# Decoder attention on eight cores: products of probabilities and values in pairs of steps, exponential in place

## What was changed

With G = 2, the products of probabilities and values of two steps are made together in every odd step from s = 3 on, into one PV bank of four 128-column parts (two for the products, two for the turned reciprocals). The reciprocals, their spreading by GpSimd, the copy of the turned reciprocals and the scaling into OT are one instruction for two steps each; the two projections come in the even steps, and the last two at the layer's end. PT has three buffers instead of two. The exponential is written over the masked scores Ms, and the tile E is gone; the views of the first and second cross-attention that lay in E lie in PT. The masking of step n now waits for the transposes of step n-2.

```diff
--- before.py
+++ after.py
@@ -32,6 +32,7 @@
 EPS = 1e-5
 EPS2 = 1e-6
 BANKS = 6
+G = 2
 ENTRIES = (0, NL)
 LASTS = (NL - 1, NG - 1)
 
@@ -288,13 +289,12 @@
         V = sb("V", [128, QT, H * HD])
         Ms = sb("Ms", [128, 2, 2, S])
         nmax = sb("nmax", [128, 2, 2])
-        E = sb("E", [128, 2, 2, S])
-        rsum = sb("rsum", [128, 2, 2])
-        rinv = sb("rinv", [128, 2, 2])
-        rx = sb("rx", [128, 2, 2, HD])
-        PT = sb("PT", [128, 2, 2, QT, 128])
-        Rsb = sb("Rsb", [128, 2, 128])
-        OT = sb("OT", [128, 2, 128])
+        rsum = sb("rsum", [128, 2, G, 2])
+        rinv = sb("rinv", [128, 2, G, 2])
+        rx = sb("rx", [128, 2, G, 2, HD])
+        PT = sb("PT", [128, G + 1, 2, QT, 128])
+        Rsb = sb("Rsb", [128, 2, G, 128])
+        OT = sb("OT", [128, 2, G, 128])
 
         kvm = sb("kvm", [128, 512])
         KBD = sb("KBD", [128, NP, 2, SK])
@@ -318,11 +318,11 @@
         rows2_sb = Ms[:, 1, 0, 0:3 * D].rearrange("p (a d) -> p a d", a=3)
         cols0_sb = sb("cols0_sb", [128, 2])
         cols2_sb = sb("cols2_sb", [128, 2])
-        xT = E[:, 0, 0, :]
-        qT1 = E[:, 0, 1, :]
-        aT1 = E[:, 1, 0, :]
-        kT1 = E[:, 1, 1, 0:SK]
-        v1 = E[0:SK, 1, 1, 128:128 + D]
+        xT = PT[:, 1, 0, :, :].rearrange("p a q -> p (a q)")
+        qT1 = PT[:, 1, 1, :, :].rearrange("p a q -> p (a q)")
+        aT1 = PT[:, 2, 0, :, :].rearrange("p a q -> p (a q)")
+        kT1 = PT[:, 2, 1, 0, 0:SK]
+        v1 = PT[0:SK, 2, 1, 1, :]
         s1 = XB[:, 0:QT, :]
         p1 = XB[:, QT:2 * QT, :]
         p1T = PT[0:SK, 0, 0, :, :].rearrange("p a q -> p (a q)")
@@ -504,15 +504,16 @@
                     add_bias(("T0", g, t), first_sb[:, g // NL, :])
 
             def step(g, s, n, own, fills):
-                if 1 <= s <= own:
-
-                    m = n - 1
-                    pool.wait_ge(rinv_ready, m + 1)
-                    if m >= 2:
-                        pool.wait_ge(r_turned, m - 1)
+                if 1 <= s <= own and s % G == 0:
+
+                    k = n // G - 1
+                    pool.wait_ge(rinv_ready, k + 1)
+                    if k >= 2:
+                        pool.wait_ge(r_turned, k - 1)
                     pool.sem_inc(pool_passed, 1)
-                    pool.tensor_copy(rx[:, m % 2, :, :], rinv[:, m % 2, :].unsqueeze(2).to_broadcast([128, 2, HD])
-                                     ).then_inc(rx_ready, 1)
+                    pool.tensor_copy(rx[:, k % 2, :, :, :].rearrange("p a h d -> p (a h) d"),
+                                     rinv[:, k % 2, :, :].rearrange("p a h -> p (a h)").unsqueeze(2)
+                                     .to_broadcast([128, 2 * G, HD])).then_inc(rx_ready, 1)
 
                 early, late = statistics_of(g, s)
                 for name in early:
@@ -747,20 +748,21 @@
 
                         dve.wait_ge(scored[h], n + 1)
                         if n >= 2:
-                            dve.wait_ge(expd[h], n - 1)
+                            dve.wait_ge(turned[h], n - 1)
                         dve.sem_inc(dve_passed, 1)
                         dve.tensor_tensor_reduce(Ms[:, n % 2, h, :], SC[h][:, :], cap[:, s // NP, :], -SCALE,
                                                  3.0e38, ALU.add, ALU.min,
                                                  nmax[:, n % 2, h:h + 1]).then_inc(capped[h], 1)
+                if 1 <= s <= own and s % G == 0:
+
+                    k = n // G - 1
+                    for h in range(2):
+                        dve.wait_ge(expd[h], n)
+                    if k >= 2:
+                        dve.wait_ge(rx_ready, k - 1)
+                    dve.sem_inc(dve_passed, 1)
+                    dve.reciprocal(rinv[:, k % 2, :, :], rsum[:, k % 2, :, :]).then_inc(rinv_ready, 1)
                 if 1 <= s <= own:
-
-                    m = n - 1
-                    for h in range(2):
-                        dve.wait_ge(expd[h], m + 1)
-                    if m >= 2:
-                        dve.wait_ge(rx_ready, m - 1)
-                    dve.sem_inc(dve_passed, 1)
-                    dve.reciprocal(rinv[:, m % 2, :], rsum[:, m % 2, :]).then_inc(rinv_ready, 1)
 
                     for name in left(g, s - 1, fills):
                         take(name)
@@ -776,9 +778,9 @@
                 if 1 <= s <= own:
                     m = n - 1
                     dve.wait_ge(turned[1], m + 1)
-                    if m >= 2:
-                        dve.wait_ge(pv_done, m - 1)
-                    dve.tensor_copy(PT[:, m % 2, 1, :, :].rearrange("p a q -> p (a q)"), TR[1][:, :]).then_inc(pt_ready[1], 1)
+                    if m > G:
+                        dve.wait_ge(pv_done, (m - G - 1) // G + 1)
+                    dve.tensor_copy(PT[:, m % (G + 1), 1, :, :].rearrange("p a q -> p (a q)"), TR[1][:, :]).then_inc(pt_ready[1], 1)
                 early, _ = statistics_of(g, s)
                 for name in early:
                     tile_sums(name, newest(name))
@@ -789,15 +791,15 @@
                     take(name)
                 for name in early:
                     variance(name)
-                if 2 <= s <= own + 1:
-                    m = n - 2
-                    dve.wait_ge(pv_done, m + 1)
-                    dve.wait_ge(r_copied, m + 1)
-                    if m >= 2:
-                        dve.wait_ge(projected, m - 1)
+                if 2 <= s <= own + 1 and (s - 1) % G == 0:
+                    k = (n - 1) // G - 1
+                    dve.wait_ge(pv_done, k + 1)
+                    dve.wait_ge(r_copied, k + 1)
+                    if k >= 2:
+                        dve.wait_ge(projected, G * (k - 1))
                     dve.sem_inc(dve_passed, 1)
-                    dve.tensor_tensor(OT[:, m % 2, :], PV[:, 0:128], Rsb[:, m % 2, :],
-                                      ALU.mult).then_inc(ot_ready, 1)
+                    dve.tensor_tensor(OT[:, k % 2, :, :].rearrange("p a q -> p (a q)"), PV[:, 0:G * 128],
+                                      Rsb[:, k % 2, :, :].rearrange("p a q -> p (a q)"), ALU.mult).then_inc(ot_ready, 1)
                 if s >= own:
                     if s == projected_step(g, tiles_of(g) - 1):
                         add_projected(g, tiles_of(g) - 1)
@@ -879,7 +881,7 @@
                 if kind == "V":
                     _, g, t, i = name
                     if g:
-                        act.wait_ge(pv_done, 4 * NP * g)
+                        act.wait_ge(pv_done, 4 * NP * g // G)
                     act.activation(V[:, t, 512 * i:512 * i + 512], Xf[:, :], ACT.Copy).then_inc(read_done(name), 1)
                 if kind == "CP":
                     act.activation(PX[:, :, :].rearrange("p a q -> p (a q)"), Xf[:, :], ACT.Copy).then_inc(read_done(name), 1)
@@ -909,12 +911,11 @@
 
             def exponentials(h, n):
                 act.wait_ge(capped[h], n + 1)
-                if n >= 2:
-                    act.wait_ge(turned[h], n - 1)
-                    act.wait_ge(rinv_ready, n - 1)
-                act.activation(E[:, n % 2, h, :], Ms[:, n % 2, h, :], ACT.Exp, scale=-1.0,
+                if n >= 2 * G:
+                    act.wait_ge(rinv_ready, n // G - 1)
+                act.activation(Ms[:, n % 2, h, :], Ms[:, n % 2, h, :], ACT.Exp, scale=-1.0,
                                bias=nmax[:, n % 2, h:h + 1],
-                               accum_out=rsum[:, n % 2, h:h + 1]).then_inc(expd[h], 1)
+                               accum_out=rsum[:, n // G % 2, n % G, h:h + 1]).then_inc(expd[h], 1)
 
             def step(g, s, n, own, fills):
                 if s < own:
@@ -923,19 +924,20 @@
                 if 1 <= s <= own:
                     m = n - 1
                     act.wait_ge(turned[0], m + 1)
-                    if m >= 2:
-                        act.wait_ge(pv_done, m - 1)
-                    act.activation(PT[:, m % 2, 0, :, :].rearrange("p a q -> p (a q)"), TR[0][:, :],
+                    if m > G:
+                        act.wait_ge(pv_done, (m - G - 1) // G + 1)
+                    act.activation(PT[:, m % (G + 1), 0, :, :].rearrange("p a q -> p (a q)"), TR[0][:, :],
                                    ACT.Copy).then_inc(pt_ready[0], 1)
                 for name in prompt(g, s, fills):
                     take(name)
-                if 2 <= s <= own + 1:
-
-                    m = n - 2
-                    act.wait_ge(pv_done, m + 1)
-                    if m >= 2:
-                        act.wait_ge(ot_ready, m - 1)
-                    act.activation(Rsb[:, m % 2, :], PV[:, 128:256], ACT.Copy).then_inc(r_copied, 1)
+                if 2 <= s <= own + 1 and (s - 1) % G == 0:
+
+                    k = (n - 1) // G - 1
+                    act.wait_ge(pv_done, k + 1)
+                    if k >= 2:
+                        act.wait_ge(ot_ready, k - 1)
+                    act.activation(Rsb[:, k % 2, :, :].rearrange("p a q -> p (a q)"), PV[:, 256:256 + G * 128],
```

(57 more changed lines are left out.)

## What the kernel has to compute

```python
def _mha(s, t, kv_w, q_w, o_w, o_b, mask):
    kv = s @ kv_w
    k, v = jnp.split(kv, 2, axis=-1)
    q = t @ q_w
    k, v, q = (_heads(k), _heads(v), _heads(q))          # 16 heads of 64
    scores = jnp.einsum('bhqd,bhkd->bhqk', q, k) * D ** (-0.5)
    scores = jnp.where(mask[:, None] == 0, jnp.float32(-1000000000.0), scores)
    attn = jax.nn.softmax(scores, axis=-1)
    o = jnp.einsum('bhqk,bhkd->bhqd', attn, v)
    o = o.transpose(0, 2, 1, 3).reshape(t.shape[0], t.shape[1], H * D)
    return o @ o_w + o_b

def step(t, p):
    tn = _ln(t, norm_g, norm_b)
    t = _mha(tn, tn, skv, sq, sow, sob, tgt_mask) + t     # 512 x 512 scores a head
    tn = _ln(t, norm_g, norm_b)
    t = _mha(src, tn, ckv, cq, cow, cob, src_mask) + t    # 32 context tokens
    tn = _ln(t, pg, pb)
    return t + (jax.nn.relu(tn @ w1 + b1) @ w2 + b2)
```

## Where the time went without the edit

| what | value |
|---|---|
| time, median of 3 runs | 1982.41 us (1982.02 to 1982.5) |
| span of the profiled execution, slowest core | 1980.2 us |
| spans of the eight cores | 1977.6 to 1980.2 us |
| TensorE matmul (PE) busy | 1863.0 us, 94% |
| TensorE weight load (PEld) busy | 1499.1 us, 76% |
| VectorE (DVE) busy | 1392.2 us, 70% |
| ScalarE (ACT) busy | 1299.0 us, 66% |
| GpSimd (POOL) busy | 335.9 us, 17% |
| mean granted TensorE clock | 0.980 to 0.981 |

### Profiler output for the unedited kernel

One profiled execution on the slowest core, in us unless ns is written; L12 is line 12 of the kernel. 1 busy time (PEld: TensorE's weight loads), 2 busy tenths in 40 slices (PEclk: granted clock), 3 DMA queues, 4 the chain that ended last, 5 costly groups with the idle time before them and its releaser, 6 DMA issues. The chain is left out here.

```text
span 1980.2 us, 46128 instructions; the slowest of 8 cores (1977.6 to 1980.2 us)
## 1 busy us (share of the span) xinstructions
PE 1863.0 (94%) x14957; PEld 1499.1 (76%) x14957; DVE 1392.2 (70%) x3908; ACT 1299.0 (66%) x3292; POOL 335.9 (17%) x846
## 2 busy tenths in 40 slices
PE   6999999999999999999976999999999999999996
PEld 3787788688778778868864887788688778778865
DVE  3687688578668768857854687688578678768854
ACT  2776676667667667766743776677577667667753
POOL 1022112102201211210211022112112202211210
PEclk9999999999999999999986999999999999999997
DMA  4200020020030002000030200120020020012000
GB/s 136 86 1 2 16 87 1 16 87 1 1 99 4 2 16 86 2 16 1 2 93 15 86 2 1 37 65 2 16 87 2 14 88 2 1 34 69 1 16 2
DMA packets 17720, 64.17 MB, mean 32 GB/s; under 512 B 4048, under 2 KB 6992, under 8 KB 13648
## 3 DMA queue, kind: packets, MB, share of 16 engines
q1 hardware_dynamic: 17488, 61.22, 10.1%
HBM read 61.15 MB, written 0.07 MB: 31 GB/s over the span
## 5 line engine op out<-in xcount | busy, mean ns | idle before, releaser
L915 ACT ACTIVATE E<-Ms,nmax 128x512 f32<-128x512 f32 x720 | 514.9, 716 | 359.0 <-DVE nmax L752 358.9
L752 DVE CUSTOM_DVE_ANT_0 Ms<-SC,cap 128x512 f32<-128x512 f32 x720 | 468.9, 688 | 92.2 <-PE SC L1117 87.6
L1150 PE MATMUL PV<-PT,V 128*64 128x128 f32 x5760 | 393.9, 279 | 0.0
L1130 PE MATMUL TR<-ident,E 128*128 128x128 f32 x2880 | 373.4, 273 | 0.8 <-ACT PT L928 0.2
L1130 PEld LDWEIGHTS TR<-ident,E 128*128 128x128 f32 x2880 | 331.4, 141 | 38.2 <-issue 20.0
L1150 PEld LDWEIGHTS PV<-PT,V 128*64 128x64 f32 x5760 | 307.0, 136 | 59.2 <-issue 56.6
L1116 PE MATMUL SC<-Kl,Z 128*128 128x512 f32 x720 | 321.6, 447 | 19.1 <-DVE Kl L692 19.1
L514 POOL COPY rx<-rinv 128x128 f32<-128x128 f32 x360 | 105.9, 294 | 1112.4 <-DVE rinv L763 1103.8
L781 DVE COPY PT<-TR 128x512 f32<-128x512 f32 x360 | 247.9, 688 | 66.0 <-PE TR L1130 61.3
L1117 PE MATMUL SC<-Kh,Z 128*128 128x512 f32 x720 | 283.6, 394 | 0.0
L928 ACT ACTIVATE PT<-TR 128x512 f32<-128x512 f32 x360 | 211.1, 586 | 12.1 <-PE TR L1130 8.2
(11 more groups left out here) (167 smaller groups left out, 2508.0 us busy)
## 6 DMA issues: line engine op xcount, KB each, us to landing
wk_sb<-wk SPq DMA_DIRECT2D x12, 1024.0 KB, 7.3
cqo_sb<-cqo SPq DMA_DIRECT2D x12, 1024.0 KB, 13.6
wv_sb<-wv SPq DMA_DIRECT2D x12, 512.0 KB, 9.2
ckv_sb<-ckv SPq DMA_DIRECT2D x12, 512.0 KB, 11.6
wq_sb<-wq SPq DMA_DIRECT2D x12, 512.0 KB, 13.2
wo_sb<-wo SPq DMA_DIRECT2D x12, 512.0 KB, 13.9
ffw_sb<-ffw SPq DMA_DIRECT2D x12, 512.0 KB, 3.2
rows_sb<-rows SPq DMA_DIRECT2D x12, 192.0 KB, 3.2
```

The costliest lines, as they stand in the source:

```text
L752: dve.tensor_tensor_reduce(Ms[:, n % 2, h, :], SC[h][:, :], cap[:, s // NP, :], -SCALE, 3.0e38, ALU.add, ALU.min, nmax[:, n % 2, h:h + 1]) ...
L915: act.activation(E[:, n % 2, h, :], Ms[:, n % 2, h, :], ACT.Exp, scale=-1.0, bias=nmax[:, n % 2, h:h + 1], accum_out=rsum[:, n % 2, h:h + ...
L1130: mm = pe.transpose(TR[h][:, c * 128:c * 128 + 128], E[:, m % 2, h, c * 128:c * 128 + 128], ident[:, :])
L1150: mm = pe.matmul(PV[HD * h:HD * h + HD, 0:128], V[:, c, pm * 128 + HD * h:pm * 128 + HD * h + HD], PT[:, m % 2, h, c, :], start=(c == 0), ...
```

## Expected

The prediction took TensorE to bound the kernel where the change acts, busy for 94% of the span. Its sum was 1982 - 45 + 23 + 8 = 1968 us, with 1938 to 2000 us as the range.

## Timing with the edit

The kernel now needs 0.9% less time.

| | before | changed |
|---|---|---|
| time, median | 1982.43 us (1982.02 to 1982.5, 4 runs) | 1965.3 us (1962.99 to 1965.97, 4 runs) |
| span of the profiled execution | 1980.2 us | 1961.2 us (time of that execution 1962.99 us) |
| first score product of the loop starts at | 53.66 us | 49.80 us |

Some executions ran longer at a lower granted clock, and they are left out of every time here. The ratio is 0.991, 95% interval 0.990 to 0.992: 17.1 us faster. The profiled execution of the changed kernel is 2.3 us under its median, and 3.9 us of the 19.0 us between the two spans lie ahead of the loop, where TensorE's wait for a load was 5.37 us in the one trace and 2.56 in the other. The loop itself is shorter by the rest, 15 us.

What follows compares the result with a forecast made beforehand.

Steps and rivals of the forecast that it cites:

- a gain of 45 us on TensorE: Attention steps: each pair of steps saves one passage in and one out, 0.25 us; 180 pairs give 45 us.
- 23 us of waits in the shortened steps: Short steps: transposes wait for ScalarE's copy of the ones before; 2 us of stalls a layer, 23 us in all.
- 8 us at the layers' ends: At a layer's end the last products come two steps together behind the last copies: an estimated 8 us.
- the passage in: From turned reciprocals to the first 64-column product: 0.20 us by starts against 0.11 us between transposes, so 0.09 us saved.
- the passage out: Weight load behind the 64-column products: idles 0.17 us with nothing waited for, taken nearly whole as 0.16 us saved.
- the prediction's terms: Short step, 3.35 to 2.38 us: transposes due at 3.39, copy ends at 3.81; about 0.8 us stall where no fill.
- The strongest way to the other side: Short steps: fills need VectorE and ScalarE too; 0.5 us lost per pair, 90 us against 45, about 2027 us; slower: 0.29.

## Afterwards

### Why the prediction was nearly right in sum, and in which steps it was not

The prediction was 1968 us; 1965.3 us were measured. It set a gain of 45 us on TensorE against 23 us of waits in the shortened steps and 8 us at the layers' ends. The direction and the mechanism were right, but two sizes and one wait were not: the gain was 20 us larger, the loss 19 us larger than forecast. That these cancelled to within 3 us was luck.

**What made the kernel faster.** TensorE bounds the attention steps, and each passage between full-width products and the 64-column products of probabilities and values costs it a bubble. With the products of two steps together a pair of steps has one passage in and one out instead of two. Putting a single full-width transpose back between the two groups of products, all else of the change kept, took the time from 1965.3 to 2015.6 us, 50.3 us in 180 pairs or 0.28 us each. That is the main cause of the measured outcome: without it the change would be 33 us slower than the kernel before. This agrees with the Trainium skill, "TensorEngine Tiling (Array Packing)", section Key Properties, by which a change of the tiling mode drains TensorE; the price here is 0.16 to 0.17 us of idle weight load at each passage by the traces, and by the starts of matmuls more than that, as follows.

**Size of the gain: 0.36 us a pair, not 0.25.** The prediction read 0.09 us from the passage in, by starts, and 0.16 us from the passage out, by the idle time of the weight load. Start to start, the reciprocals' transposes before the products went from 2 x 0.20 to 0.31 us (0.09, as predicted), the 32 products with the start behind them from 2 x 1.02 to 1.90 us (0.14, nearly as predicted), and the projections from 2 x 0.25 to 0.37 us (0.13, not foreseen). This last term belongs to the passage out as well: behind the 64-column products the second matmul of a projection starts 0.21 us after the first, behind full-width transposes 0.11 us, and the changed kernel has all its projections there. So the step that missed is the size of the passage out, some 0.27 us a pair, because its price was taken from the idle time of the weight load and not from the starts of the matmuls behind it. The kernel in which one passage in and one out were put back agrees: it lost 0.30 us in each undisturbed pair, more than the 0.09 and 0.14 us of the first two terms. 180 pairs make 65 us, where 45 were predicted.

**The waits of the short steps: about 50 us, not 31.** The loop is 15 us shorter by the traces, so of 65 us gained some 50 were given back. The prediction named the right effect: a step without products of values is 2.7 us long where it was 3.8, and the other engines' chains aren't shorter. It named the wrong chain as the costly one. It charged 23 us to the transposes' wait for ScalarE's copy of the transposes before. Such waits are there, 0.28 us behind step 6 for ScalarE's copy, and about as much in step 17 for VectorE's:

```profile
283.20 0.69 DVE L783 COPY PT<-TR 128x512 f32<-128x512 f32 x1
...
284.01 0.42 PEld L1132 LDWEIGHTS TR<-ident,Ms 128*128 128x128 f32 x4 [0.29 <-issue]
```

The weight load of head 1's four transposes starts 0.29 us late, after that copy's end at 283.89 us. The price of one such wait was near: the prediction's terms add to 0.7 us (it wrote 0.8) for a short step without a fill, and step 6 holds a query fill of 0.44 us. But by the lengths of the pairs these two take 0.6 us a layer, 7 us in all, and not 23. As much again goes in step 18: the query product there stands 0.5 us for VectorE's query splits, and its pair loses 0.66 us a layer, 7 us. The pair from step 26 loses 0.19 us, 2 us in all, part of it a wait for ScalarE's copy of the cross-attention's probabilities. (Each is a pair's difference from before, less the 0.36 us that a pair gains.) The largest loss was not in the prediction: 1.0 to 1.1 us in each of the three steps of a layer that hold the transposes of the normalised tokens, (0.67 + 0.73 + 0.73 + 3 x 0.36) x 11 = 35 us. TensorE waited 78.1 us for the normalised tokens instead of 40.0.

**Why TensorE stood there.** VectorE reaches the normalisation late in the step, and TensorE now comes to it 1.1 us earlier. With the normalisation ahead of two query splits on VectorE the changed kernel took 1951.9 us, 13.4 us less, and its wait in step 12 fell from 1.27 to 0.24 us; the same move gave the kernel before 7.7 us. So VectorE's order accounts for part of the loss only. More than half of what it released in steps 12 and 20 came back as the next wait: the cross scores stood for ScalarE's copy of the transposed tokens, behind the two exponentials, and steps 13 and 21 grew by 0.55 us. What remains is a short step in which both engines have more to do than TensorE, and the fills that need them stand in it. That this unevenness as such is the cause is read from the traces; a kernel with the same passages saved and even steps wasn't tried. Moving the transposes of the tokens to the odd step instead gave 1996.2 us, 31 us more, because the cross scores then followed them in one step and waited for ScalarE (21.5 us), and a query product behind them waited for VectorE (17.9 us); it shows no more than that the place of these fills is worth more than the change.

**The layers' ends.** From the last step's start to the next layer's first step the changed kernel needs 0.35 us more in most layers and 2.3 us more in the middle of the program, 6.4 us in all, where 8 were estimated. But this stretch also holds work that step 30 no longer has: with that step, 1.3 us shorter, an ordinary layer's end is 0.9 us shorter than before, more than two pairs gain. Apart from the 2.3 us the predicted loss isn't there; that the fills at the end cover the later last products is likely but wasn't tested.

**What counted for nothing.** Written in place of the masked scores the exponential changed nothing: on the kernel before alone 1982.0 against 1982.6 us. The instructions that the change saves on VectorE (42 us), ScalarE (18 us) and GpSimd (32 us) gave no time of their own that could be seen: the undisturbed pairs are shorter by what TensorE's starts account for, 0.36 us.

**The strongest way to the other side** was that the fills don't cover the short steps and 0.5 us are lost in each pair. On average 50 us in 180 pairs is 0.28 us, over half of that; it is concentrated in a few steps that hold fills which themselves need VectorE and ScalarE, while most short steps with plain query fills lose nothing (step 18 is the exception). That reason was given with it, and it was right in kind.

### What to carry to other kernels

When TensorE is the bound, list its order of full-width and narrower products and price each passage by starts, not by busy time; then group the narrow products over steps, as far as buffers allow. Grouping makes steps uneven: for every short step ask which fills in it wait for VectorE or ScalarE, and in which place of those engines' order the wanted instruction stands, before counting the gain. Price a passage by the starts of several matmuls behind it: the second one can be late too. In this kernel the instructions saved on the other engines were worth nothing that could be seen.

### What the runs showed that was not expected

A wait of TensorE can be missing from the idle times. The kernel before waited 0.30 us for the normalised tokens in each of two tiles of a layer where the timeline's rows show no idle time, and 7.7 us were gained by one moved instruction of VectorE. The modelled end of a matmul lies 0.17 us after the next one could start here (0.28 us drawn, 0.11 us from start to start), so 0.17 us of the wait are hidden and 0.13 us are left as a gap between two rows; distances between starts show the whole. This is in keeping with the Trainium skill, "Perfetto Trace Analysis", section Tensor Engine Instruction (MATMUL, LD_WEIGHTS), which calls the TensorE time in a profile a model rather than a measurement.

A passage also slows the matmul behind the first one. The first full-width product starts 0.20 us behind the last 64-column product, whether it is a projection, a score product or a transpose; and if it is a projection, its second matmul comes another 0.21 us later instead of 0.11. The idle time of the weight load (0.17 us) shows only the first of the two.
